# Two statistics parts and the split of the turned rows put in another order on VectorE, and one semaphore on GpSimd

## Chip, cores and metric

One core of one Trainium2 chip. The metric is the device time of one execution in microseconds (us). The kernel before was timed in 3 runs: 664.65 us median, 663.22 to 665.5 us.

## The reference

Sixteen images (3x224x224) are cut into 196 patches of 768 values, turned into tokens of 192 values by a matrix product, and put behind a class token with positions added. 128 text rows are appended, so that an image has S = 325 rows. Then come a layer norm, attention without a softmax, in which the scores are multiplied by a decay mask, a residual, a second layer norm, and a mixture of experts:

```
h = concat([cls, patches @ W.T + b]) + pos;  h = concat([h, txt])
q, k, v = split(layernorm(h) @ W_qkv + b_qkv)
h = h + ((q @ k.T) / sqrt(192) * M) @ v          # M: 0.99 ** (i - j), i >= j
x = layernorm(h);  sig = sigmoid(x @ Wg.T);  choice = sig + e_bias
the 6 best experts of choice per row, weights 2.5 * sig / sum of the 6
h + routed experts (at most 192 rows each) + shared expert
```

The layer norm needs the mean and the variance of every row, then 1/sqrt(variance + 1e-5).

## The kernel before

The kernel has two stages. The images stage takes the 16 images one after the other, 325 rows each in three tiles of 128, 128 and 69 rows. The experts stage behind it runs the shared expert and the 128 routed experts. The change lies in the images stage.

Every engine has its own queue, written out by hand; within a queue the order is fixed, and semaphores tie the queues together. In step n of the images stage several images are in work at once: image n+2 gets its tokens and first statistics, image n+1 goes through attention, image n through the second norm and the expert logits, image n-1 through the choice of experts. Steps 2 to 5, 6 to 8 and 10 to 13 are hardware loops on VectorE and ScalarE; steps 0, 1 and 9 are written out, and the last two images are written out behind the loops, in an order of their own.

TensorE in step n (`step`, its loop runs over steps 2 to 13): turn (transpose) the normed rows of image n+1 (L1160, L1163), first part of the tokens of n+2 (L1145), `query` (L1175), `value` (L1124), second part of the tokens (L1140 to L1142, split into high and low parts from image 4 on), running counts of n-1 (L1220), `score` (L1192, L1193), turn the second normed rows of image n (L1160, L1163), `attend` (L1203), `logits` (L1124). `query` waits for the low part of image n+1's turned rows from VectorE (L1537), and its fourth pass for the second part of that split (L1540). The second part of the tokens waits for `p_lo` from GpSimd (L717). `logits` waits for the second split (L1546).

VectorE in step n (`step`):

```
residual(n); residual_stats(n); split_turned(n + 1)
choose(n - 1); values(n + 1); token_rows(n + 2)
decay(n + 1); count_full(n - 1); chosen_weights(n - 1)
split_lo(n); weight_sums(n - 1); shared()
```

`residual` (L1575, L1577) adds the attention to the rows. `stats` (L1526, L1532) takes per-row statistics of three tiles, waits for its own semaphore, and aggregates them into mean and variance; `residual_stats` and `token_rows` (L1562) call it. `split_turned` (L1537, L1540) and `split_lo` (L1545, L1546) take the low part, value minus rounded value, of the turned rows that ScalarE rounded; `split_lo` waits until ScalarE has rounded both halves (`split_hi`, L825 and L826), and ScalarE for the turn on TensorE. `decay` (L1595) multiplies three score tiles by the mask; `attend` needs each. `count_full` is L1652. `chosen_weights` (L1637, three instructions, each with a read of its accumulator) writes the routing weights and their sums; `weight_sums` (L1643, L1647) waits for the sums and takes 2.5/sum. `shared` prepares a piece of the shared expert's weights (L1704, L1709, L1715, L1720).

GpSimd (`rstd_pool`, for each norm): variance + eps (`ve`, L679), minus mean (`below`, L680), then the power -0.5 (L682, one pass over 128x3 numbers), then `shift` (L684). After that of the second norm of image n it makes `p_lo` (L717) of image n+2, copies that image's text rows (L712), and does the power of its first norm. ScalarE then writes the normed rows (L835), and later `weights` (L858).

`wait_apart` puts each wait into an instruction of its own, with an increment of a semaphore that nobody reads behind it.

Of the kernel before, what the change touches and what calls it, by code (L numbers as in the profile page):

```python
# [23 lines left out]
ALU = mybir.AluOpType  # L24
# [60 lines left out]
EPS = 1e-5  # L85
# [6 lines left out]
def wait(eng, sem, value):  # L92

    if isinstance(value, int) and value <= 0:
        return
    eng.wait_ge(sem, value)


def wait_apart(eng, passed, *waits):


    for sem, v in waits:
        if not isinstance(v, int) or v > 0:
            eng.wait_ge(sem, v)
            eng.sem_inc(passed, 1)


def by_turns(n):

    return bass.ds((n % 2) * 3, 3)  # L110


def build(nc, xp, txt, wtok, wgu, wdn, wsg, wsu, wsd, w_first, c_base, c_late,
# [5 lines left out]
    with ExitStack() as ctx:  # L119
# [3 lines left out]
        def sem(name):  # L123
            return ctx.enter_context(nc.semaphore(name))
# [68 lines left out]
        h0 = sb("h0", [128, 6, D])  # L193
# [20 lines left out]
        for i, y, hiA, loA, st in ((1, y1, y1_hiA, y1_loA, y1_B), (2, y2, y2_hiA, y2_loA, y2_B)):  # L214
# [6 lines left out]
                s_rstd=sem(f"rstd{i}_ready"), s_y=sem(f"y{i}_ready"), s_T=sem(f"y{i}T_in_psum"),  # L221
                s_hi=sem(f"y{i}T_hi_ready"), s_lo=sem(f"y{i}T_split"), bankA=psum[5 if i == 1 else 3],
                bankB=psum[6 if i == 1 else 4]))
        n1, n2 = norm
# [276 lines left out]
        with nc.Block() as block:  # L501
# [172 lines left out]
            def rstd_pool(pool, c, n):  # L674

                wait_apart(pool, passed, (c["s_mv"], n + 1))
                if isinstance(n, int) and n == 1:
                    wait_apart(pool, passed, (c["s_rstd"], n))
                pool.tensor_scalar(c["ve"][:, :], c["mv"][:, :, 1], EPS, None, ALU.add)  # L679
                pool.tensor_scalar(c["below"][:, :], c["mv"][:, :, 0], -1.0, None, ALU.mult).then_inc(c["s_ve"], 1)  # L680
                wait_apart(pool, passed, (c["s_ve"], n + 1), (c["s_y"], n))
                pool.tensor_tensor(c["rstd"][:, :], c["ve"][:, :], half_neg[:, :], ALU.pow).then_inc(c["s_pow"], 1)  # L682
                wait_apart(pool, passed, (c["s_pow"], n + 1))
                pool.tensor_tensor(c["shift"][:, :], c["below"][:, :], c["rstd"][:, :], ALU.mult).then_inc(c["s_rstd"], 1)  # L684

            @block.gpsimd
            def _(pool):
# [44 lines left out]
                for n in range(2):  # L732
                    rstd_pool(pool, n1, n)
# [780 lines left out]
            def _(dve):  # L1514
# [7 lines left out]
                dve.wait_ge(base_set, 1)  # L1522

                def stats(c, h, n):
                    for t in range(3):
                        ins = dve.bn_stats(c["stats"][0:TL[t], t, :], h[0:TL[t], t, :])  # L1526
                    ins.then_inc(c["s_stats"], 1)
                    wait_apart(dve, passed, (c["s_stats"], n + 1))
                    if isinstance(n, int) and n == 1:
                        dve.wait_ge(c["s_ve"], n)  # L1530
                    for t in range(3):
                        ins = dve.bn_aggr(c["mv"][0:TL[t], t, :], c["stats"][0:TL[t], t, :])  # L1532
                    ins.then_inc(c["s_mv"], 1)

                def split_turned(n):
                    dve.wait_ge(y1_hiA_ready, n + 1)
                    dve.tensor_tensor(n1["loA"][:, 0:S], yT_A[:, :], n1["hiA"][:, 0:S].bitcast(F32),  # L1537
                                      ALU.subtract).then_inc(y1_A_split, 1)
                    dve.wait_ge(n1["s_hi"], n + 1)
                    dve.tensor_tensor(n1["st"][DB:128, 0:S], yT_B[0:DB, :], n1["st"][0:DB, 0:S].bitcast(F32),  # L1540
                                      ALU.subtract).then_inc(n1["s_lo"], 1)
# [7 lines left out]
                def token_rows(n):  # L1549
                    dve.wait_ge(tok_mm, n + 1)  # L1550
                    if isinstance(n, int) and n == 0:
                        dve.wait_ge(t1_in, 16)
                        for t in range(2):
                            ins = dve.tensor_tensor(h0[:, t, :], tok_0_ps[t], addend[:, t, :], ALU.add)
                        ins.then_inc(h0_ready, 1)
                    elif isinstance(n, int) and n == 1:
                        dve.wait_ge(t1_1_in, 16)
                        dve.tensor_tensor(h0[:, 3, :], tok_ps[:, 0:D], addend[:, 0, :], ALU.add)
                        dve.tensor_tensor(h0[:, 4, :], tok_ps[:, D:2 * D], addend_1[:, :], ALU.add).then_inc(h0_ready, 1)
                    else:  # L1560
                        dve.wait_ge(t1_in, 16 * n)
                        dve.tensor_tensor(h0[:, bass.ds((n % 2) * 3, 2), :],  # L1562
                                          tok_ps[:, 0:2 * D].rearrange("p (t c) -> p t c", t=2), addend[:, :, :],
                                          ALU.add).then_inc(h0_ready, 1)
                    if isinstance(n, int) and n < 2:
                        dve.wait_ge(text_in[n], 16)

                    wait_apart(dve, passed, (h0_ready, n + 1), (h0_txt, n - 1))
                    stats(n1, h0[:, by_turns(n), :], n)

                def residual(n):
                    dve.wait_ge(pv_mm, n + 1)
# [8 lines left out]
                def residual_stats(n):  # L1581
                    dve.wait_ge(h1_ready, n + 1)
                    stats(n2, h1, n)
# [4 lines left out]
                    dve.tensor_tensor(v_sb[0:TL[2], 2, :], pv2_ps[0:TL[2], 0:D], b_v[0:TL[2], 0, :],  # L1588
                                      ALU.add).then_inc(v_ready, 1)

                def decay(n):
                    for t in range(3):
                        r, w = TL[t], S - t * 128
                        dve.wait_ge(sc_mm, 3 * n + (3 if t else 1))
                        dve.tensor_tensor(scores[0:r, SOFF[t]:SOFF[t] + w], sc_ps[t][0:r, 0:w],  # L1595
                                          mask[0:r, SOFF[t]:SOFF[t] + w], ALU.mult).then_inc(sc_ready, 1)
# [29 lines left out]
                def choose(n):  # L1626
                    choices(n)
                    best_of(n)
                    chosen_of(n)

                def chosen_weights(n):

                    dve.wait_ge(chosen_ready, n + 1)
                    wait(dve, w_ready, n)
                    for t in range(3):
                        r = TL[t]
                        ins = dve.scalar_tensor_tensor(w_raw[0:r, t, :], sig[0:r, t, :], 1.0, chosen[0:r, t, :],  # L1637
                                                       ALU.mult, ALU.mult, accum_out=w_sum[0:r, t:t + 1])
                        ins.then_inc(wraw_ready, 1)

                def weight_sums(n):
                    dve.wait_ge(wraw_ready, 3 * n + 3)
                    dve.tensor_scalar(w_sum2[:, :], w_sum[:, :], 1e-20, 1.0 / SCALE, ALU.add,  # L1643
                                      ALU.mult).then_inc(wsum_ready, 1)
                    dve.wait_ge(wsum_ready, n + 1)
                    wait(dve, w_ready, n)
                    dve.reciprocal(w_inv[:, :], w_sum2[:, :]).then_inc(winv_ready, 1)  # L1647
# [7 lines left out]
                def step(n, shared=None):  # L1655
                    ahead = not isinstance(n, int) or n < B - 2
                    more = not isinstance(n, int) or n < B - 1
                    behind = not isinstance(n, int) or n > 0
                    residual(n)
                    residual_stats(n)  # L1660
                    if more:
                        split_turned(n + 1)
                    if behind:
                        choose(n - 1)
                    else:
                        token_rows(n + 2)
                    if more:
                        values(n + 1)
                    if ahead and behind:
                        token_rows(n + 2)  # L1670
                    if more:
                        decay(n + 1)
                    if behind:
                        count_full(n - 1)
                        chosen_weights(n - 1)
                    split_lo(n)
                    if behind:
                        weight_sums(n - 1)
                    if shared is not None:
                        shared()  # L1680

                dve.wait_ge(pool_set, 2)
                token_rows(0)
                dve.wait_ge(v_hi_set, 1)
                dve.tensor_tensor(qv_lo[:, :, MC:MC + D], raw_v, qv_hi[:, :, MC:MC + D].bitcast(F32), ALU.subtract)
                dve.wait_ge(m_hi_set, 1)
# [2 lines left out]
                dve.tensor_copy(b_q[:, 0:1], bias_ps[:, 0:1])  # L1689
                dve.tensor_copy(b_q[0:MC - 128, 1:2], bias_ps[0:MC - 128, 1:2]).then_inc(qv_lo_set, 1)  # L1690
                token_rows(1)
                split_turned(0)
                dve.wait_ge(bv_in, 16)
                values(0)
# [36 lines left out]
                with dve.Fori(2, SPLIT_AT[0]) as i:  # L1731
                    step(i, lambda: shared_lo(0, i - 2))
# [398 lines left out]
```

## Time and profile before

| | us |
|---|---|
| median of 3 runs | 664.65 |
| lowest, highest | 663.22, 665.5 |
| the profiled execution, span from the first to the last instruction | 664.2 |
| its TensorE busy, VectorE busy | 648.6, 507.6 |
| logits of step 7 begin, of step 8, of step 9 | 139.87, 154.30, 168.43 |

The profile of the one execution prints its span and no further time of its own. Read it by the stage: TensorE has work nearly all the time, so what a change brings shows only where TensorE is held back, step by step. In the rows below, L12 is line 12 of the kernel, `x3` counts instructions that are merged, and a bracket gives the idle time of the engine just before and what ended it. PEld is TensorE's weight load, which runs ahead of the product.

### The profile page before, as it was taken

The numbers are of one execution on the slowest core, as the hardware profiler recorded it, in microseconds if no ns is written. First come the engines' busy times: TensorE is split into PE (matmuls) and PEld (weight loads), VectorE is DVE, ScalarE is ACT, GpSimd is POOL, SyncE is SP. The second block draws the span as 40 slices with busy tenths as digits, with TensorE's granted clock in tenths as the row PEclk, the third lists the DMA queues.
The fourth block names the chain that finished last, engine by engine and source line by source line (L and its number), as shares of the span: only waits on it lengthen the run. The fifth ranks groups of instructions, "written<-read, shape, count | busy, mean of one in ns | idle before, by whom it ended". The sixth has DMA issues, their size and how long they took to land.

```text
span 664.2 us, 17345 instructions
## 1 busy us (share of the span) xinstructions
PE 648.6 (98%) x4837; PEld 618.0 (93%) x4838; DVE 507.6 (76%) x1552; ACT 367.5 (55%) x877; POOL 228.6 (34%) x324
## 2 busy tenths in 40 slices
PE   8999999999999999989999999999999999999997
PEld 7899899998889888879999999999999999999996
DVE  2568888888888888585878787878787878787863
ACT  1466566565566566454646464646464646464642
POOL 3223334433433310122343444343434443434340
PEclk9999999999999999999999999999999999999999
DMA  8365444535544222622546353545454545454542
GB/s 237 118 203 151 145 147 137 156 120 154 165 138 142 95 84 64 177 48 43 124 83 142 80 142 79 134 88 131 93 119 105 116 108 112 112 110 114 106 117 54
DMA packets 75188, 79.54 MB, mean 120 GB/s; under 512 B 6505, under 2 KB 67065, under 8 KB 75162
## 3 DMA queue, kind: packets, MB, share of 16 engines
q1 hardware_dynamic: 61642, 64.74, 32.8%
q0 software_dynamic: 11760, 12.31, 12.6%
q10 hardware_dynamic: 1760, 2.19, 1.2%
q8 instruction: 10, 0.16, 0.1%
q14 instruction: 16, 0.13, 0.1%
HBM read 51.91 MB, written 19.32 MB: 107 GB/s over the span
## 4 chain that ended last, share of the span: by engine, by line
PE 76%; DVE 9%; DMA 5%; issue 4%; ACT 2%; SPq 1%; POOL 1%; DVEq 1%; POOLq 0%; ACTq 0%
PE bank L1348 22%; PE bank L1313 12%; PE bank L1124 7%; PE bank L1365 7%; PE bank L1145 5%; PE bank L1175 4%; PE bank L1366 3%; PE bank L1327 2%; PE bank L1328 2%; PE bank L1329 2%; DMA h<-txt 2%; DMA down_w<-wdn 1%; DVE stats L1526 1%; DVE w_raw L1637 1%; PE bank L1203 1%
## 5 line engine op out<-in xcount | busy, mean ns | idle before, releaser
L1827 DVE TENSOR_TENSOR s_inter<-s_gate,bank 128x384 f32<-128x384 f32 (+1 forms) x112 | 60.2, 538 | 43.9 <-PE bank L1348 35.4
L1365 PE MATMUL bank<-s_dn,s_in_hi 128*128 128x384 f32 (+1 forms) x287 | 87.5, 366 | 1.0 <-DVE s_in_lo L1835 1.0
L962 ACT ACTIVATE s_gate<-bank 128x384 f32<-128x384 f32 (+1 forms) x112 | 53.2, 477 | 57.7 <-PE bank L1348 52.0
L762 POOL DMA_INDIRECT result<-y_rows,put_idx x40 | 64.1, 1602 | 54.3 <-DVE y_rows L1814 38.7
L1348 PE MATMUL bank<-all_hiA,s_hi 128*128 (+4 forms) x210 | 73.8, 351 | 2.3 <-DVE s_inter L1827 2.3
L1366 PE MATMUL bank<-s_dn,s_in_lo 128*128 128x192 f32 (+1 forms) x287 | 72.1, 251 | 0.0
L835 ACT ACTIVATE y<-h,shift,rstd 128x192 f32<-128x192 f32 (+2 forms) x96 | 45.6, 538 | 45.3 <-POOL shift L684 43.9
L1348 PE MATMUL bank<-all_B,s_lo 128*128 (+4 forms) x210 | 70.1, 334 | 0.0
L1348 PE MATMUL bank<-all_B,s_hi 128*128 (+4 forms) x210 | 70.1, 334 | 0.0
L1348 PE MATMUL bank<-all_loA,s_hi 128*128 (+4 forms) x210 | 69.9, 333 | 0.0
L1348 PE MATMUL bank<-all_hiA,s_lo 128*128 (+4 forms) x210 | 69.8, 333 | 0.0
L954 ACT ACTIVATE gate<-bank 116x192 f32<-116x192 f32 x80 | 26.5, 331 | 66.7 <-PE bank L1313 66.5
L679 POOL TENSOR_SCALAR ve<-mv 128x3 f32<-128x3 f32 x32 | 9.6, 301 | 136.8 <-DVE mv L1532 136.8
L1365 PEld LDWEIGHTS bank<-s_dn,s_in_hi 128*128 128x128 f32 (+1 forms) x287 | 53.8, 187 | 2.2 <-DVE s_in_lo L1835 1.8
L1366 PEld LDWEIGHTS bank<-s_dn,s_in_lo 128*128 128x128 f32 (+1 forms) x287 | 54.5, 190 | 0.0
L752 POOL DMA_INDIRECT x_rows<-yw_rows,get_idx x46 | 44.1, 959 | 27.1 <-POOL get_idx L748 20.1
L1835 DVE TENSOR_TENSOR s_in_lo<-s_inter,s_in_hi 128x384 fp32r<-128x384 f32 (+1 forms) x98 | 52.9, 540 | 0.7 <-ACT s_in_hi L970 0.6
L970 ACT ACTIVATE s_in_hi<-s_inter 128x384 fp32r<-128x384 f32 (+1 forms) x98 | 49.4, 505 | 3.3 <-DVE s_inter L1827 3.3
L1790 DVE TENSOR_TENSOR gu_lo<-raw_gu,gu_hi 128x928 fp32r<-128x928 f32 x42 | 46.9, 1117 | 1.0 <-ACT gu_hi L936 1.0
L1327 PE MATMUL bank<-down_hi,inter_hi 116*96 116x192 f32 x160 | 42.4, 265 | 0.0
L1313 PE MATMUL bank<-x_loA,gu_hi 128*116 128x192 f32 x160 | 42.3, 265 | 0.0
L1313 PE MATMUL bank<-x_st,gu_hi 128*116 128x192 f32 x160 | 42.2, 264 | 0.0
(236 smaller groups left out, 2121.0 us busy)
## 6 DMA issues: line engine op xcount, KB each, us to landing
raw_gu<-wgu SPq DMA_DIRECT2D x22, 464.0 KB, 3.7
raw_gu<-wgu SPq DMA_DIRECT2D x44, 232.0 KB, 5.2
patches<-xp SPq DMA_DIRECT2D x14, 588.0 KB, 4.5
down_w<-wdn SPq DMA_DIRECT2D x22, 348.0 KB
result<-s_rows POOLq DMA_DIRECT2D x12, 288.0 KB
result<-h SPq DMA_DIRECT2D x16, 192.0 KB
yw_rows<-y SPq DMA_DIRECT2D x16, 192.0 KB
all_hiA<-y_hiA SPq DMA_DIRECT2D x16, 162.5 KB, 2.6
```

The source lines that it names most:

```text
L762: pool.indirect_dma_start(acc[:, :], bass.IndirectOffsetOnAxis(ap=put_idx[:, h:h + 1], axis=0), y_rows[:, h, :], None, compute_op=ALU.add) ...
L962: act.activation(s_gate[m % 2][0:r, 0:width], up_banks(m, alone)[0][0:r, 0:width], ACT.Silu).then_inc(s_gate_ready, 1)
L970: act.activation(s_in_hi[:, m, 0:width], s_inter[m % 2][:, 0:width], ACT.Copy).then_inc(s_hi_ready, 1)
L1124: mm = pe.matmul(ps, x, w, start=i == 0, stop=i == 4)
L1313: mm = pe.matmul(ps, w, x[:, :], start=i == 0, stop=i == 4)
L1327: pe.matmul(ps, inter_hi[:, m, rows], w_hi[:, m, :], start=m == 0, stop=False)
L1348: mm = pe.matmul(ps[0:r, 0:width], w, x, start=i == 0, stop=i == 4)
L1365: pe.matmul(bank[0:r, 0:2 * D], s_in_hi[:, m, rows], s_dn[:, m, :], start=m == 0, stop=False)
L1366: pe.matmul(bank[0:r, 0:D], s_in_lo[:, m, rows], s_dn[:, m, 0:D], start=False, stop=False)
L1790: dve.tensor_tensor(gu_lo[n % 2][:, h, :], raw_gu[n % 2][:, h, :], gu_hi[n % 2][:, h, :].bitcast(F32), ALU.subtract).then_inc(gu_split, 1)
L1827: dve.tensor_tensor(s_inter[m % 2][0:r, 0:width], s_gate[m % 2][0:r, 0:width], up, ALU.mult).then_inc(s_inter_ready, 1)
L1835: dve.tensor_tensor(lo_part, s_inter[m % 2][0:r, 0:width], hi_part.bitcast(F32), ALU.subtract).then_inc(s_lo_ready, 1)
```

## The change

On GpSimd, the semaphore that says that `ve` is there is raised by `ve` itself and no longer by `below` behind it; the power waits for it. On VectorE, `stats` is parted into `tile_stats` (three instructions and the semaphore) and `row_stats` (wait, three aggregates). For steps 1 to 13 the `row_stats` of image n+2 runs inside `decay(n + 1)`, behind its first tile and ahead of the second. In the same steps `split_lo(n)` comes ahead of `chosen_weights(n - 1)`. Where the aggregates of image 1 waited for `below` of image 0, they wait for its `shift`. The orders of the other engines are as they were, and no transfer is moved.

```
@@ rstd_pool
-    pool.tensor_scalar(c["ve"][:, :], c["mv"][:, :, 1], EPS, None, ALU.add)
-    pool.tensor_scalar(c["below"][:, :], c["mv"][:, :, 0], -1.0, None, ALU.mult).then_inc(c["s_ve"], 1)
+    pool.tensor_scalar(c["ve"][:, :], c["mv"][:, :, 1], EPS, None, ALU.add).then_inc(c["s_ve"], 1)
+    pool.tensor_scalar(c["below"][:, :], c["mv"][:, :, 0], -1.0, None, ALU.mult)
     wait_apart(pool, passed, (c["s_ve"], n + 1), (c["s_y"], n))
     pool.tensor_tensor(c["rstd"][:, :], c["ve"][:, :], half_neg[:, :], ALU.pow).then_inc(c["s_pow"], 1)
@@ stats
 def stats(c, h, n):
+    tile_stats(c, h, n)
+    row_stats(c, n)
+
+def tile_stats(c, h, n):
     for t in range(3):
         ins = dve.bn_stats(c["stats"][0:TL[t], t, :], h[0:TL[t], t, :])
     ins.then_inc(c["s_stats"], 1)
+
+def row_stats(c, n):
     wait_apart(dve, passed, (c["s_stats"], n + 1))
     if isinstance(n, int) and n == 1:
-        dve.wait_ge(c["s_ve"], n)
+        dve.wait_ge(c["s_rstd"], n)
     for t in range(3):
         ins = dve.bn_aggr(c["mv"][0:TL[t], t, :], c["stats"][0:TL[t], t, :])
     ins.then_inc(c["s_mv"], 1)
@@ token_rows
-    stats(n1, h0[:, by_turns(n), :], n)
+    tile_stats(n1, h0[:, by_turns(n), :], n)
@@ decay
-def decay(n):
+def decay(n, rows_of=None):
     for t in range(3):
+        if t == 1 and rows_of is not None:
+            row_stats(n1, rows_of)
@@ step (VectorE)
             token_rows(n + 2)
+            row_stats(n1, n + 2)
...
-            decay(n + 1)
+            decay(n + 1, n + 2 if ahead and behind else None)
         if behind:
             count_full(n - 1)
-            chosen_weights(n - 1)
         split_lo(n)
         if behind:
+            chosen_weights(n - 1)
             weight_sums(n - 1)
```

In the opening, `row_stats(n1, 0)` and `row_stats(n1, 1)` follow `token_rows(0)` and `token_rows(1)` directly.

## Rows read from the trace of the kernel before

**Rows 1.** The page, first line: the span of the profiled execution.

```profile
span 664.2 us, 17345 instructions
```

**Rows 2.** Who waited for whom, 68 to 212 us: total, times, longest, in us.

```profile
POOL rstd L682 <- POOL below L680: 5.6, 20, 0.3
PEld bank L1124 <- DVE y_B L1546: 4.4, 11, 0.5
```

**Rows 3.** The chain that ended last, step 8, 141 to 155.5 us: start, length.

```profile
147.43 0.20 PE bank L1140
...
149.05 0.10 PE bank L1142
...
153.75 0.50 DVE y_B L1546
...
154.30 1.22 PE bank L1124 x9
```

**Rows 4.** Timeline of step 8, 149.2 to 157.2 us: start, length, engine, line.

```profile
150.25 0.88 DVE L1526 BATCH_NORM_STATS2 stats<-h 128x6 f32 x3 [0.26 <-DVE h L1562]
...
151.27 0.31 DVE L1532 BATCH_NORM_AGGREGATE mv<-stats 128x2 f32<-128x6 f32 x3
...
152.19 0.44 ACT L825 ACTIVATE y_hiA<-bank 128x325 fp32r<-128x325 f32 x1 [1.36 <-PE bank L1163]
...
152.53 0.42 ACT L826 ACTIVATE y_B<-bank 64x325 fp32r<-64x325 f32 x1
152.60 1.25 POOL L682 TENSOR_TENSOR rstd<-ve,half_neg 128x3 f32<-128x3 f32 x1 [0.28 <-POOL below L680]
152.62 0.28 DVE L1637 SCALAR_TENSOR_TENSOR w_raw<-sig,chosen 128x128 f32<-128x128 f32 x1
...
153.26 0.48 DVE L1545 TENSOR_TENSOR y_loA<-bank,y_hiA 128x325 fp32r<-128x325 f32 x1
...
154.03 0.19 POOL L684 TENSOR_TENSOR shift<-below,rstd 128x3 f32<-128x3 f32 x1 [0.18 <-POOL rstd L682]
154.28 0.17 DVE L1643 TENSOR_SCALAR w_sum<-w_sum 128x3 f32<-128x3 f32 x1
...
155.74 0.97 ACT L858 ACTIVATE w_rows<-w_raw,w_inv 128x128 f32<-128x128 f32 x3
```

**Rows 5.** Timeline of the turn from step 7 to step 8, 139.5 to 147.4 us.

```profile
139.84 0.17 DVE L1643 TENSOR_SCALAR w_sum<-w_sum 128x3 f32<-128x3 f32 x1
...
141.18 0.56 DVE L1575 TENSOR_TENSOR h<-bank,h 128x384 f32<-128x384 f32 x1 [0.18 <-issue]
...
142.92 0.43 ACT L817 ACTIVATE y_hiA<-bank 128x325 fp32r<-128x325 f32 x1
...
143.38 0.50 DVE L1537 TENSOR_TENSOR y_loA<-yT_A,y_hiA 128x325 fp32r<-128x325 f32 x1
...
143.98 0.19 PEld L1175 LDWEIGHTS bank<-y_hiA,qv_hi 128*128 128x128 f32 x1
...
144.03 0.49 DVE L1540 TENSOR_TENSOR y_B<-yT_B,y_B 64x325 fp32r<-64x325 f32 x1
...
144.58 0.19 PEld L1175 LDWEIGHTS bank<-y_B,qv_hi 128*128 128x128 f32 x1
...
146.26 1.00 POOL L717 TENSOR_TENSOR p_lo<-patches,p_hi 128x420 fp32r<-128x420 f32 x1
...
147.21 0.34 POOL L712 COPY h<-txt 69x192 f32 x1
...
147.32 0.14 PEld L1140 LDWEIGHTS bank<-wt_hi,p_hi 128*70 128x70 f32 x1
```

**Rows 6.** The same chain in step 9, which VectorE has written out.

```profile
161.89 0.09 PE bank L1140
...
163.49 0.28 PE bank L1220 x3
...
168.43 1.60 PE bank L1124 x15
```

More of the change, by code:

```diff
@@ L678, in rstd_pool @@
                     wait_apart(pool, passed, (c["s_rstd"], n))
-                pool.tensor_scalar(c["ve"][:, :], c["mv"][:, :, 1], EPS, None, ALU.add)
-                pool.tensor_scalar(c["below"][:, :], c["mv"][:, :, 0], -1.0, None, ALU.mult).then_inc(c["s_ve"], 1)
+                pool.tensor_scalar(c["ve"][:, :], c["mv"][:, :, 1], EPS, None, ALU.add).then_inc(c["s_ve"], 1)
+                pool.tensor_scalar(c["below"][:, :], c["mv"][:, :, 0], -1.0, None, ALU.mult)
                 wait_apart(pool, passed, (c["s_ve"], n + 1), (c["s_y"], n))
@@ L1524, in stats, with tile_stats @@
                 def stats(c, h, n):
+                    tile_stats(c, h, n)
+                    row_stats(c, n)
+                def tile_stats(c, h, n):
                     for t in range(3):
@@ L1527, in stats, with row_stats @@
                     ins.then_inc(c["s_stats"], 1)
+                def row_stats(c, n):
                     wait_apart(dve, passed, (c["s_stats"], n + 1))
                     if isinstance(n, int) and n == 1:
-                        dve.wait_ge(c["s_ve"], n)
+                        dve.wait_ge(c["s_rstd"], n)
                     for t in range(3):
@@ L1568, in token_rows @@
                     wait_apart(dve, passed, (h0_ready, n + 1), (h0_txt, n - 1))
-                    stats(n1, h0[:, by_turns(n), :], n)
+                    tile_stats(n1, h0[:, by_turns(n), :], n)
                 def residual(n):
@@ L1589, in values, with decay @@
                                       ALU.add).then_inc(v_ready, 1)
-                def decay(n):
+                def decay(n, rows_of=None):
                     for t in range(3):
+                        if t == 1 and rows_of is not None:
+                            row_stats(n1, rows_of)
                         r, w = TL[t], S - t * 128
@@ L1666, in step @@
                         token_rows(n + 2)
+                        row_stats(n1, n + 2)
                     if more:
@@ L1671, in step @@
                     if more:
-                        decay(n + 1)
+                        decay(n + 1, n + 2 if ahead and behind else None)
                     if behind:
                         count_full(n - 1)
-                        chosen_weights(n - 1)
                     split_lo(n)
                     if behind:
+                        chosen_weights(n - 1)
                         weight_sums(n - 1)
@@ L1683, in _ @@
                 token_rows(0)
+                row_stats(n1, 0)
                 dve.wait_ge(v_hi_set, 1)
@@ L1691, in _ @@
                 token_rows(1)
+                row_stats(n1, 1)
                 split_turned(0)
```

## The prediction

> **What bounds the kernel now.** I read the page first for the span, 664.2 us [rows 1]. The page prints no further time of that execution; it lies 0.45 under the median of the three runs, 664.65, so I sum against 664.2 and add the difference to the median. Then I took the table of waits over the images stage: TensorE's weight loads wait for the second split of VectorE 11 times, 4.4 us together [rows 2]. That is the wait the change is aimed at. The chain that ended last shows the same in step 8: second part of the tokens done at 149.05 + 0.10 = 149.15, then VectorE until the split at 153.75 + 0.50, then logits at 154.30, 5.15 after the tokens [rows 3]. In step 9 TensorE alone carries that stretch: tokens done at 163.49, logits at 168.43, 4.94 [rows 6]. So at most 0.21 us a step is to be had at the logits.
>
> The timelines show two more places where TensorE has nothing to spare. The first is `query`: VectorE's low part of the turned rows ends at 143.38 + 0.50 = 143.88, the query's first load starts at 143.98, and its fourth pass at 144.58, 0.06 behind the end of the second half of that split, 144.03 + 0.49 [rows 5]. VectorE comes to this split out of an unbroken run from `w_sum` at 139.84 on, and ScalarE's rounding that it needs is there at 142.92 + 0.43 = 143.35, just in time [rows 5]. Whatever makes VectorE later here makes the query later by the same amount. The second place is `p_lo`: it ends on GpSimd at 147.26, and the second part of the tokens loads at 147.32 [rows 5]; the chain prints its first product as 0.20 there [rows 3] and 0.09 where nothing is late [rows 6], a stall of 0.11. Nine of steps 2 to 13 show that stall, three do not, and step 1 has no `p_lo`.
>
> Hence one loop sets a step: low split, query, value, tokens, score, turn, ScalarE's rounding, second split, rest of VectorE, next low split. From `w_sum` at 139.84 to `w_sum` at 154.28 it takes 14.44 us [rows 4, 5].
>
> **The change part by part**, in us after 149.15, where the tokens of the step are done.
>
> 1. Second split ahead of the weighting. Before, VectorE starts `w_raw` at 3.47 (152.62), spends 0.64 on three of them up to the split's start at 153.26, and begins `w_sum` at 5.13 (154.28), 1.02 after the split's start [rows 4]. Afterwards the split would be next at 3.47 or somewhat sooner, but its data is not there: ScalarE, which has itself waited 1.36 for TensorE's turn, ends the second half of its rounding at 152.53 + 0.42 = 152.95, that is 3.80 [rows 4]. With 0.04 for the semaphore (the pass from 143.35 to 143.38 was 0.03 [rows 5]) the split starts at 3.84 and ends about 4.82, before 5.10. TensorE comes to the logits at 4.94 [rows 6], so they begin at 4.94, and 0.21 is gained there.
>
> 2. The weighting behind the split. `w_raw` used to lie over the time in which ScalarE rounded; that cover is gone. Now VectorE waits for ScalarE with nothing to do, and the 0.64 follow. `w_sum` begins at 3.84 + 1.02 + 0.64 + 0.02 (it now waits for sums written just before it) = 5.52 in place of 5.13. That is **0.39 later**. Behind it stand `w_inv`, the piece of shared weights, the residual, its statistics and the low split, all VectorE's own work with gaps of issue (0.18 ahead of the residual [rows 5]) and no wait for another engine. `w_sum` to the end of the low split takes 143.88 - 139.84 = 4.04 [rows 5] and stays so. The query is 0.39 later in every changed step, 13 of them. The 0.21 at the logits only lets TensorE reach the query sooner and wait there longer. ScalarE's `w_rows`, which need `w_inv`, start at 155.74, that is 6.59 [rows 4]; 5.52 and two short instructions come before that, so they cost nothing.
>
> 3. Aggregates between two decays. Between `tile_stats` (ends 150.25 + 0.88 = 151.13) and the aggregates (151.27) VectorE waits 0.14 for itself [rows 4]; a decay now covers that. The first score tile is ready sooner, the aggregates end later by about 0.2 (a decay tile starts some 0.4 before the next instruction, less the 0.14 and an overlap of about 0.07; an estimate). What VectorE saves, about 0.2, it waits away ahead of the split (part 1), so I take 0 for it. The later aggregates delay GpSimd's power of image n+2 by 0.2, which part 4 gives back. Where image 1's aggregates wait for a `shift`, that is in the opening, once; 0.
>
> 4. GpSimd. The power starts 0.28 behind `below` [rows 2, 4]. When it waits for `ve`, its waits can pass while `below` runs. A `COPY` on the same engine, with two such waits of its own, starts at 147.21, before `p_lo` has ended [rows 5], so I take the whole 0.28 from each power; the ends are 0 and about 0.33. For the second norm that brings `p_lo` 0.28 forward against the low split, and the 0.11 stall is gone in nine steps. For the first norm it cancels the 0.2 of part 3, and the turn ahead of the query has the 0.39 to spare anyway. Outside the stretch, the chain passes through such a power twice, in the opening and in the last image, which gives 2 x 0.28 = 0.56.
>
> Sum: 13 x 0.39 = 5.07, less 9 x 0.11 = 0.99, less 0.56: **+3.5 us**, 664.2 to 667.7, and for the median 664.65 + 3.5 = 668.1. No transfer is moved, and the experts stage just starts later. A measurement of this kernel can tell about 0.3%, 2.0 us, from no change, so this is slower.
>
> A rule that speaks against the new place of the weighting is weighed by a row. `w_raw` reads two tiles; before, it started at 152.62 beside a power that had started at 152.60 and ran 1.25, and it took its 0.28 regardless [rows 4]. So the sum holds no wait of VectorE for GpSimd. The Trainium skill, SBUF — State Buffer, section "SBUF: two separate sides", says that GpSimd and a VectorE instruction with two inputs in SBUF share a pair of ports, and that whichever starts first shuts the other out for the whole instruction. By that, `w_raw` would have waited for the power until 153.85; the trace does not agree.
>
> **The rivals.**
>
> *The wait at the logits was all there was: faster.* If the later `w_sum` were absorbed before the query, each loop step could fall to the 14.13 that step 9 takes (168.43 - 154.30 [rows 3, 6]), 0.31 less than 14.44. Over the eleven waits of rows 2 and with the 0.56, that is -4.0: 660.7. For it speaks that rows 2 name this wait and no other. Against it speak the 0.06 between the low split and the query's fourth pass, and the 0.03 of spare time ahead of the low split [rows 5]. It decides from the point where VectorE's low split ends no later than TensorE's first part of the tokens.
>
> *The delay is partly absorbed: no change.* VectorE has gaps of issue between `w_inv` and the residual, one of 0.18 [rows 5]. If that work of its queue could run while `w_raw` does, each step loses 0.21 and not 0.39: 13 x 0.21 - 0.99 - 0.56 = +1.2, 665.8. If all the 0.39 were absorbed there, -1.55: 663.1. Against it: the queue must still pass `w_sum`'s and `w_inv`'s own waits before it comes to these gaps.
>
> *GpSimd gains nothing* (its waits take as long as before): `p_lo` stalls on, +5.07, 669.7.
>
> *GpSimd holds up the weighting.* At its new place `w_raw` would begin near 4.8, where GpSimd's `shift` (0.19, at 154.03, or 4.88, before [rows 4]) also falls. If VectorE had to wait for it, up to 0.19 x 13 = 2.5 would come on top: 670.6. The row with `w_raw` beside the power speaks against it. It is what the port rule of the Trainium skill's page SBUF — State Buffer, in the same section, would make of this place.
>
> **How the numbers follow.** My forecast 0.58, with a range of its own from 666.8 to 669.6 (GpSimd's gain between nothing and 0.33, the gaps half absorbed); partly or wholly absorbed 0.20; faster 0.14; GpSimd without gain 0.05; held up at the port 0.03. Slower by over 0.3% is 0.58 + 0.05 + 0.03 = 0.66, within 0.3% 0.20, faster 0.14. The range, 663.0 to 670.0, takes in the forecast, the absorbed cases and GpSimd without gain, and leaves out the faster rival and the port.
>
> **What would show it.** Right: TensorE's loads at L1175 wait for VectorE's `y_loA` (L1537), 0.3 us or more a step; VectorE idles about 0.5 ahead of L1545 behind ScalarE's L826; the waits of logits for L1546 shrink to little; the power starts at `below`'s end; the step between logits is about 14.7. The idle time ahead of L1537, where ScalarE sets it, stays small. Wrong: a step under 14.4 us, no wait at L1175, `w_sum` less than 0.2 later after the tokens, or `p_lo` still followed at once by the tokens' loads.

## The result, and the profile after

The changed kernel takes 666.41 us in the median of 12 runs (665.14 to 668.83), the kernel before 664.70 in 12 runs beside it. The ratio is 1.0028, 95% interval 1.0015 to 1.0041: slower by 1.7 us, where +3.5 was forecast. The profiled execution after has a span of 664.1 us, no longer than the 664.2 of before [rows 1], although its images stage is longer; the rest of a kernel this size varies by as much from one execution to the next, so the total is read from the medians, and the cause from the stage.

For that I take one stretch that holds all the steps that differ: from the end of the low split (`y_loA` of `split_turned`) in step 1 to the same in step 14. Before, it is 43.07 to 229.90, 186.83 us; after, 42.95 to 231.58, **188.63 us**, +1.80.

The table of waits after, 68 to 212 us, each with total, times and longest:

```profile
DVE y_loA L1551 <- ACT y_B L826: 5.4, 10, 0.5
PEld bank L1175 <- DVE y_loA L1543: 4.6, 10, 0.6
...
PEld bank L1124 <- DVE y_B L1552: 3.1, 10, 0.3
```

Two waits are new. VectorE idles ahead of the second split (L1551) 0.5 us in each step until ScalarE has rounded, and TensorE's query (L1175) waits for VectorE's low split. The wait of the logits has shrunk from 4.4 over 11 [rows 2] to 3.1 over 10, no more.

The timeline of step 8 after, the counterpart of [rows 4]:

```profile
153.03 0.61 POOL L679 TENSOR_SCALAR ve<-mv 128x3 f32<-128x3 f32 x1 [4.48 <-DVE mv L1538]
153.14 0.40 DVE L1660 SCALAR_TENSOR_TENSOR images_full<-late,room,images_full 128x192 f32<-128x192 f32 x1
...
153.62 0.42 ACT L826 ACTIVATE y_B<-bank 64x325 fp32r<-64x325 f32 x1
...
153.92 0.88 POOL L682 TENSOR_TENSOR rstd<-ve,half_neg 128x3 f32<-128x3 f32 x1
154.07 0.50 DVE L1551 TENSOR_TENSOR y_loA<-bank,y_hiA 128x325 fp32r<-128x325 f32 x1 [0.54 <-ACT y_B L826]
...
155.11 0.29 DVE L1645 SCALAR_TENSOR_TENSOR w_raw<-sig,chosen 128x128 f32<-128x128 f32 x1
155.13 0.19 PEld L1124 LDWEIGHTS bank<-g_hi,y_hiA 128*128 128x128 f32 x1 [0.31 <-DVE y_B L1552]
...
155.86 0.17 DVE L1651 TENSOR_SCALAR w_sum<-w_sum 128x3 f32<-128x3 f32 x1
```

And the chain that ended last, the counterpart of [rows 3]: start, length.

```profile
141.30 0.18 DVE w_sum L1651
...
145.25 1.83 PE bank L1175 x10
...
148.62 0.09 PE bank L1140
...
150.13 0.10 PE bank L1142
```

The tokens are done at 150.13 + 0.10 = 150.23. ScalarE's rounding ends at 154.04, the split starts at 154.07, 3.84 after the tokens, and the logits load at 155.13, 4.90 after them, against 5.15 before. The three weightings follow, and `w_sum` begins at 155.86, 5.63 after the tokens, against 5.13. The first product of the tokens' second part is 0.09 and no longer 0.20: the stall behind `p_lo` is gone. The chain now runs through `w_sum`, the low split and the query; before, from 68 to 212 us, it came through neither `w_sum` nor the low split.

The turn from step 7 to step 8 after, the counterpart of [rows 5]:

```profile
141.30 0.17 DVE L1651 TENSOR_SCALAR w_sum<-w_sum 128x3 f32<-128x3 f32 x1
...
143.73 0.43 ACT L817 ACTIVATE y_hiA<-bank 128x325 fp32r<-128x325 f32 x1
...
144.51 0.31 DVE L1538 BATCH_NORM_AGGREGATE mv<-stats 128x2 f32<-128x6 f32 x3
...
144.74 0.46 DVE L1543 TENSOR_TENSOR y_loA<-yT_A,y_hiA 128x325 fp32r<-128x325 f32 x1
...
145.23 0.49 DVE L1546 TENSOR_TENSOR y_B<-yT_B,y_B 64x325 fp32r<-64x325 f32 x1
145.25 0.19 PEld L1175 LDWEIGHTS bank<-y_hiA,qv_hi 128*128 128x128 f32 x1 [0.43 <-DVE y_loA L1543]
...
145.78 0.19 PEld L1175 LDWEIGHTS bank<-y_B,qv_hi 128*128 128x128 f32 x1
```

ScalarE is ready at 144.16, long before the low split at 144.74, which ends at 145.20; its second half starts at once, at 145.23, and the query's fourth pass loads at 145.78, 0.58 behind the end of the first half. Before, that was 0.70 [rows 5]. The low split that follows ends at 159.50 here, 14.30 later (step 9 is written out); from step 7 to step 8 it was 14.57, where before the step was 14.44. The +1.80 is not spread evenly: from the low split of step 1 to that of step 2 it is +0.64 (15.30 against 14.66), and in the twelve steps behind that it lies between -0.13 and +0.34.

### The profile page after: what moved, and what is told of

It is laid out like the page before. It is cut to its first block, busy times and chain, and to the rows that moved or that the text cites. A ratio compares the mean times of both kernels' runs of the same rounds, so it can differ in the third digit from the quotient of the medians.

```text
span 664.1 us, 17345 instructions
## 1 busy us (share of the span) xinstructions
PE 647.4 (97%) x4837; PEld 617.1 (93%) x4838; DVE 506.3 (76%) x1552; ACT 367.4 (55%) x877; POOL 229.9 (35%) x324
## 4 chain that ended last, share of the span: by engine, by line
PE 72%; DVE 10%; issue 6%; DMA 5%; ACT 2%; SPq 1%; POOL 1%; DVEq 1%; POOLq 0%; ACTq 0%
PE bank L1348 22%; PE bank L1313 12%; PE bank L1365 7%; PE bank L1175 4%; PE bank L1124 4%; PE bank L1366 3%; PE bank L1192 2%; PE bank L1327 2%; PE bank L1193 2%; DVE stats L1530 2%; PE bank L1328 2%; PE bank L1329 2%; DMA h<-txt 2%; DMA down_w<-wdn 1%; DVE w_raw L1645 1%
## 5 line engine op out<-in xcount | busy, mean ns | idle before, releaser
L762 POOL DMA_INDIRECT result<-y_rows,put_idx x40 | 66.5, 1662 | 55.1 <-DVE y_rows L1825 39.5
L835 ACT ACTIVATE y<-h,shift,rstd 128x192 f32<-128x192 f32 (+2 forms) x96 | 45.6, 538 | 47.5 <-POOL shift L684 47.5
L679 POOL TENSOR_SCALAR ve<-mv 128x3 f32<-128x3 f32 x32 | 11.3, 354 | 148.2 <-DVE mv L1538 148.2
L1313 PE MATMUL bank<-x_st,gu_lo 128*116 128x192 f32 x160 | 42.3, 264 | 0.0
```

Source lines behind the costliest of these rows:

```text
L762: pool.indirect_dma_start(acc[:, :], bass.IndirectOffsetOnAxis(ap=put_idx[:, h:h + 1], axis=0), y_rows[:, h, :], None, compute_op=ALU.add) ...
L835: ins = act.activation(c["y"][0:r, t, 0:D], h[0:r, t, :], ACT.Identity, bias=c["shift"][0:r, t:t + 1], scale=c["rstd"][0:r, t:t + 1])
L1313: mm = pe.matmul(ps, w, x[:, :], start=i == 0, stop=i == 4)
```

## The experiments

The change has three parts: **P**, the power that waits for `ve` alone; **A**, the aggregates between two decays; **S**, the split ahead of the weighting. Every mixture of them was run.

| kernel | median, before beside it | ratio, interval | stretch |
|---|---|---|---|
| before | | | 186.83 |
| P | 663.32, 665.1 | 0.9968, 0.9952 to 0.9984 | 185.79 |
| S | 669.3, 665.1 | 1.0057, 1.0037 to 1.0077 | 190.14 |
| A | 673.68, 665.1 | 1.0130, 1.0098 to 1.0161 | 194.74 |
| P, A | 664.8, 665.1 | 0.9988, 0.9972 to 1.0004 | 187.22 |
| A, S | 668.79, 665.12 | 1.0061, 1.0043 to 1.0079 | 190.32 |
| P, S | 666.61, 665.12 | 1.0024, 1.0009 to 1.0039 | 188.64 |
| P, A, S: the change | 666.41, 664.70 | 1.0028, 1.0015 to 1.0041 | 188.63 |

**P alone.**

```
-    pool.tensor_scalar(c["below"]..., ALU.mult).then_inc(c["s_ve"], 1)
+    the increment on c["ve"]; the rest as before
```

> Only GpSimd's part of the change: the power waits for ve alone. Theory A (GpSimd's power sets p_lo, and p_lo holds the second part of the tokens by 0.11 us in nine steps; the chain passes the power twice outside): 1.0 to 1.5 us faster than before, and TensorE's first load of L1140 no longer follows p_lo's end by 0.06. Theory B (the power is off the path, its gain is only idle time): within 0.3 us of before.

2.1 us faster by the ratio. The timeline of GpSimd in this run:

```profile
144.05 0.56 POOL L680 TENSOR_SCALAR below<-mv 128x3 f32<-128x3 f32 x1
144.58 1.14 POOL L682 TENSOR_TENSOR rstd<-ve,half_neg 128x3 f32<-128x3 f32 x1
...
146.06 1.00 POOL L717 TENSOR_TENSOR p_lo<-patches,p_hi 128x420 fp32r<-128x420 f32 x1
...
151.99 0.23 POOL L680 TENSOR_SCALAR below<-mv 128x3 f32<-128x3 f32 x1
152.19 1.55 POOL L682 TENSOR_TENSOR rstd<-ve,half_neg 128x3 f32<-128x3 f32 x1
```

The power starts before `below` has ended (144.58 against 144.61; 0.28 behind it before [rows 2, 4]), `p_lo` comes 0.20 sooner (146.06, 146.26 in [rows 5], with the low split of both at 143.88), and the chain prints 0.09 for the first product behind it. Theory A holds, and the stretch, 1.04 shorter, is what it gave; the 2.1 of the whole time is more than its 1.0 to 1.5, though the interval, 1.1 to 3.2 us, takes that in. What was not expected is the power of the first norm: it takes 1.55 and no longer 1.25 [rows 4].

**S alone.**

```
     count_full(n - 1)
-    chosen_weights(n - 1)
 split_lo(n)
+    chosen_weights(n - 1)
     weight_sums(n - 1)
```

> Only the second split ahead of the weighting; GpSimd and the aggregates as before. Theory A (VectorE's later aggregates of the second norm also push GpSimd's p_lo, so that without the faster power nothing is given back): 0.4 to 0.5 us in each of 13 steps, 4.5 to 6 us slower than before. Theory B (the parts add up on their own: the whole change is 1.7 slower, and GpSimd gives nothing): 1.5 to 2 us slower. If the parts add up and GpSimd gives 1.5: about 3.2 us slower.

3.8 us slower by the ratio, the stretch +3.3. The interval, 2.5 to 5.1 us, does not part the sum of the parts (3.2) from theory A's 4.5 to 6; the stretch does, with 0.2 us a step and not 0.4 to 0.5. The step is 14.65; with P it is 14.53. So P gives 0.12 a step under S, the stall behind `p_lo`.

**A alone.**

```
 for t in range(3):
+    if t == 1 and rows_of is not None:
+        row_stats(n1, rows_of)
     ... decay tile t ...
```

> Only the aggregates between two decays. Theory A (the split and w_sum come 0.2 sooner, but the aggregates 0.2 later, and before the change ScalarE's turned rows, which hang on those aggregates through GpSimd, set the low split): 0 to 2 us slower than before, with w_sum about 0.2 sooner after the tokens. Theory B (VectorE alone sets the step, so the 0.2 counts): 2 to 2.6 us faster.

8.6 us slower by the ratio, far outside what either theory gave. The step from 1 to 2 is 16.07 (14.66 before), steps 2 to 5 are 14.37 to 14.68, and the loop steps from step 6 on 14.84, but for two, between 177 and 209 us, which are 15.85. In these two the granted clock had fallen for a time. The busy times of windows show it: us, busy time and count of TensorE, its weight loads, VectorE, ScalarE and GpSimd, then the mean granted clock, the share and the rate of DMA:

```profile
140.00:155.00 15.00, 14.25 (x113) 13.04 (x112) 11.98 (x50) 8.59 (x23) 5.27 (x10) 1.00 0.44 132
190.10:193.50 3.40, 3.28 (x13) 3.21 (x14) 1.28 (x6) 3.04 (x11) 1.66 (x4) 0.50 0.28 90
```

In the second window the clock is at the lower of its two levels, 1.2 GHz. Just before, TensorE had stood idle ahead of a turn for longer than in step 8 (1.30 against 0.74), mostly because `shift` on GpSimd had taken 0.67 in place of 0.19:

```profile
190.22 0.80 PE L1160 MATMUL bank<-ident,y 128*128 128x128 f32 x3 [1.30 <-ACT y L835]
```

Of the 2.0 us that the two steps are longer than their neighbours, 0.6 is that longer wait, and by subtraction some 1.4 are left for the clock. Why it fell there is not shown: in step 1 of the same execution TensorE stood idle for 1.60 ahead of the turn, and the clock stayed. The other 6.5 of the 7.9 us by which the stretch has grown are not the clock's. Their cause stands in the timeline of step 8:

```profile
155.74 0.86 POOL L679 TENSOR_SCALAR ve<-mv 128x3 f32<-128x3 f32 x1 [5.49 <-DVE mv L1538]
155.84 0.40 DVE L1660 SCALAR_TENSOR_TENSOR images_full<-late,room,images_full 128x192 f32<-128x192 f32 x1
...
156.17 0.28 DVE L1645 SCALAR_TENSOR_TENSOR w_raw<-sig,chosen 128x128 f32<-128x128 f32 x1
...
156.66 0.34 POOL L680 TENSOR_SCALAR below<-mv 128x3 f32<-128x3 f32 x1
...
158.71 0.55 ACT L835 ACTIVATE y<-h,shift,rstd 128x192 f32 x1 [1.96 <-POOL shift L684]
```

GpSimd's `ve`, 384 numbers, takes 0.86 where it took 0.24 before. It lies under `count_full` (L1660) and the weighting (L1645), which run in one piece behind the decays; with the aggregates 0.2 later, `ve` has moved under them. The power and ScalarE's rows follow late, and the turn of the next step waits for them. This run's table of waits has, from 68 to 212 us, TensorE's turn behind L835 with 6.4 us over 9 times, where before has no such entry in that stretch.

**P and A: the split undone.**

```
     count_full(n - 1)
+    chosen_weights(n - 1)
 split_lo(n)
-    chosen_weights(n - 1)
     weight_sums(n - 1)
```

> The whole change with the weighting put back ahead of the second split: power and aggregates stay. Theory A (the weighting's place is what costs; the other two parts help each other): 2.5 to 4 us faster than the kernel before, 661 to 662, a step about 14.2. Theory B (the weighting's place costs little, the later aggregates are what costs): no more than 1 us faster than before, or slower.

Theory B's outcome: 0.8 us faster, not apart from no change. Against P alone, A costs 1.3 us here. `ve` is at 0.86 again.

**The same with a weighting that reads one tile.**

```
-    dve.scalar_tensor_tensor(w_raw, sig, 1.0, chosen, ALU.mult, ALU.mult, accum_out=w_sum)
+    dve.tensor_scalar(w_raw, sig, 1.0, 0.0, ALU.mult, ALU.add, accum_out=w_sum)
```

> As the run with the split undone, but the weighting reads one tile in place of two (it leaves out the product with the chosen mask, so the routing weights are not masked). Theory A (a VectorE instruction with two inputs in SBUF keeps GpSimd's small instructions out): ve of the first norm falls from 0.86 to 0.5 or less, and the run is 1 to 3 us faster than the one with the split undone. Theory B (it is only that VectorE is busy): ve stays near 0.86 and the time within 0.7 us of it.

660.51 against 665.12, ratio 0.9944 (0.9922 to 0.9965); the stretch 183.05, 4.2 us less than with P and A. The two timelines of step 8, first with two tiles read, then with one:

```profile
152.33 0.86 POOL L679 TENSOR_SCALAR ve<-mv 128x3 f32<-128x3 f32 x1 [5.34 <-DVE mv L1538]
152.43 0.40 DVE L1660 SCALAR_TENSOR_TENSOR images_full<-late,room,images_full 128x192 f32<-128x192 f32 x1
...
152.76 0.28 DVE L1645 SCALAR_TENSOR_TENSOR w_raw<-sig,chosen 128x128 f32<-128x128 f32 x1
...
153.26 0.32 POOL L680 TENSOR_SCALAR below<-mv 128x3 f32<-128x3 f32 x1
```

```profile
149.55 0.61 POOL L679 TENSOR_SCALAR ve<-mv 128x3 f32<-128x3 f32 x1 [4.48 <-DVE mv L1538]
149.66 0.40 DVE L1660 SCALAR_TENSOR_TENSOR images_full<-late,room,images_full 128x192 f32<-128x192 f32 x1
...
149.98 0.27 DVE L1645 TENSOR_SCALAR_CACHE_REDUCE w_raw<-sig 128x128 f32<-128x128 f32 x1
...
150.24 0.24 POOL L680 TENSOR_SCALAR below<-mv 128x3 f32<-128x3 f32 x1
```

VectorE is as busy in both, with instructions as long (0.28 and 0.27). `ve` falls from 0.86 to 0.61, `below` from 0.32 to 0.24, and `ve` now ends about 0.2 behind the start of the weighting, soon after `count_full`, which still reads two tiles. Theory A in kind, but `ve` stays above the 0.5 that it named. `below` ends 0.93 behind the start of `ve` in place of 1.25, 0.32 sooner, and the loop steps from step 6 on went from 14.52 to 14.18. The gain, 4.3 us by the medians, was larger than expected; four early steps fell to between 13.82 and 13.95. The instruction differs in more than the tile that it no longer reads, since it is another operation too, and no run parts the two.

**A and S: the power undone.**

```
-    the increment of s_ve on c["ve"]
+    the increment of s_ve on c["below"], as before
```

> The whole change with GpSimd's power as before; aggregates and split stay. Theory A (GpSimd's faster power pays for part of the change): 1.5 to 3.5 us slower than the whole change, 668 to 670. Theory B (with the query waiting for VectorE the power has time to spare): 666 to 667.

668.79, theory A: without P the change would have lost twice as much (0.61% against 0.28%).

**P and S: the aggregates undone.**

```
     token_rows(n + 2)
+    row_stats(n1, n + 2), directly, and no longer inside decay
```

> The faster power and the split ahead of the weighting, with the aggregates back ahead of the decays. Theory A (in this order the query waits for VectorE's weighting, so what the aggregates do to the first norm's power is hidden): within 0.7 us of the whole change, 665.5 to 667. Theory B (the later aggregates cost what they cost without the split, 1.5): 664.5 to 665.2.

666.61, and the stretch within 0.01 of the change's. Theory A: where S is in, A does nothing. Both `ve` and power of the first norm differ (0.24 and 1.14 here, 0.61 and 0.88 with A), but the query waits for VectorE in both.

**P with two weightings ahead of the split, one behind.**

```
     count_full(n - 1)
+    chosen_weights(n - 1, tiles 0 and 1)
 split_lo(n)
+    chosen_weights(n - 1, tile 2)
     weight_sums(n - 1)
```

> The faster power alone, and of the three weightings two ahead of the second split and one behind it. Theory A (VectorE's idle time ahead of the split is worth two weightings): split near 3.85 us after the tokens, w_sum about 5.2, 0.5 to 2 us faster than the faster power alone, 661.3 to 662.8. Theory B (the turn ahead of the query is set by GpSimd's first power, not by the split): as the faster power alone, 663 to 663.6; theory C (any weighting behind the split costs as in the whole change): 664 or more.

664.75, ratio 0.9995 (0.9983 to 1.0008), and the loop steps 14.32 as with P alone. In the timeline of steps 8 and 9 the split does start sooner; what stays is the power:

```profile
152.94 1.55 POOL L682 TENSOR_TENSOR rstd<-ve,half_neg 128x3 f32<-128x3 f32 x1
...
153.68 0.48 DVE L1545 TENSOR_TENSOR y_loA<-bank,y_hiA 128x325 fp32r<-128x325 f32 x1
...
155.04 1.43 ACT L835 ACTIVATE y<-h,shift,rstd 128x192 f32 x3 [1.45 <-POOL shift L684]
...
156.60 0.49 PE L1160 MATMUL bank<-ident,y 128*128 128x128 f32 x3 [0.23 <-ACT y L835]
```

Logits would have let TensorE go on sooner, but the turn (L1160) waits for ScalarE's rows of the next image, 0.23 here, and those for the power of 1.55. Theory B for the steps, though the time alone lies in theory C's range. The median is 1.4 above P's, of which the stretch shows 0.4; the rest I can't place.

**P with `count_full` behind the weight sums.**

```
-    count_full(n - 1)
     chosen_weights(n - 1)
 split_lo(n)
     weight_sums(n - 1)
+    count_full(n - 1)
```

> The faster power alone, with count_full behind the weight sums in place of ahead of the weighting. Theory A (VectorE's idle time ahead of the split takes the weighting, the split starts near 3.85 after the tokens, and the power of the first norm runs beside fewer two-input instructions and is shorter than 1.55): 1 to 2.5 us faster than the faster power alone, 660.8 to 662.3. Theory B (the power stays near 1.55 and holds the turn): 663 to 663.8.

**661.77, ratio 0.9937 (0.9918 to 0.9956)**: the fastest kernel here that computes the reference, 4.2 us below the one before. Theory A. Its step 8, tokens done 148.43:

```profile
151.57 0.28 DVE L1637 SCALAR_TENSOR_TENSOR w_raw<-sig,chosen 128x128 f32<-128x128 f32 x1
151.59 1.22 POOL L682 TENSOR_TENSOR rstd<-ve,half_neg 128x3 f32<-128x3 f32 x1
...
151.82 0.42 ACT L826 ACTIVATE y_B<-bank 64x325 fp32r<-64x325 f32 x1
...
152.27 0.50 DVE L1545 TENSOR_TENSOR y_loA<-bank,y_hiA 128x325 fp32r<-128x325 f32 x1
...
153.31 0.17 DVE L1643 TENSOR_SCALAR w_sum<-w_sum 128x3 f32<-128x3 f32 x1
...
153.84 0.42 DVE L1652 SCALAR_TENSOR_TENSOR images_full<-late,room,images_full 128x192 f32<-128x192 f32 x1 [0.16 <-issue]
```

The weighting fits into the time in which ScalarE rounds (it ends at 152.27, ScalarE at 152.24), the split starts at 3.84 as in the change, and `w_sum` at 4.88 in place of 5.63. Behind the split stands `count_full` alone, partly in a gap of issue. The power is 1.22.

**Two places for one more instruction.** A 128x128 copy on VectorE, to see whether VectorE has time to spare ahead of the low split.

```
     weight_sums(n - 1)
+    dve.tensor_scalar(probe, ident, 1.0, None, ALU.mult)     # on before, and on P
...
     residual(n)
+    dve.tensor_scalar(probe, ident, 1.0, None, ALU.mult)     # on P
     residual_stats(n)
```

> The kernel before, with one more VectorE instruction (128x128, about 0.15 to 0.25 us; its result is not used) behind weight_sums in 13 steps. Theory A (p_lo hangs on VectorE's second-norm aggregates without slack): the instruction's length counts in nearly each step, 1.5 to 3 us slower than the kernel before. Theory B (the low split had 0.14 and 0.12 of slack behind ScalarE, and so has the step): 0 to 0.7 us slower.

> The faster power alone, with the same added instruction. Theory A (with p_lo earlier, ScalarE's and GpSimd's later rows set the low split, and VectorE has about 0.25 of slack): 0 to 0.7 us slower than the faster power alone, 663.3 to 664.0. Theory B (VectorE's run is unbroken, as the prediction had it): 1.5 to 3 us slower than it, 665 to 666.3.

> The faster power alone, with the 128x128 instruction of the probes (0.20 us, result not used) between the residual and its statistics, in all steps, where no gap of issue can hide it. Theory A (ScalarE's rounding, not VectorE, sets the low split, with about 0.25 us of slack for VectorE): the stretch from the low split of step 1 to that of step 14 grows by less than 0.9 us over the 185.8 of the faster power alone, and the time by 0 to 1 us. Theory B (VectorE's run is unbroken): the stretch grows by 2 us or more, and so does the time.

On the kernel before: 666.47, ratio 1.0017 (1.0003 to 1.0030), the stretch +0.47. On P, behind the weight sums: 665.19, ratio 0.9994 (0.9981 to 1.0006), the stretch +0.17. On P, ahead of the statistics: 663.85, ratio 0.9979 (0.9964 to 0.9995), the stretch -0.26. By the time alone the first lies between its two theories, the second in theory B's range and the third in theory A's; none of the three answers the question, for VectorE hardly ran longer. With the probe behind the weight sums:

```profile
154.59 0.17 DVE L1644 TENSOR_SCALAR w_sum<-w_sum 128x3 f32<-128x3 f32 x1
...
154.88 0.20 DVE L1680 TENSOR_SCALAR probe<-ident 128x128 f32<-128x128 f32 x1
...
155.18 0.56 DVE L1717 TENSOR_TENSOR s_dn<-raw_sd,s_dn  x1
```

The piece of shared weights starts 0.59 behind `w_sum`, as without the probe (154.16 to 154.76 with P alone): 0.20 us of work has vanished in a gap of issue. Ahead of the statistics it vanished as well, in the time in which they wait for the residual's own semaphore: they start 0.40 behind the residual's second instruction, 0.38 without it. The median of the second probe, 1.9 above P alone, doesn't go with its stretch, and that stays open. The question itself is answered by the trace of the kernel before, which the next section reads.

## Why the prediction was right or wrong

*What bounds, and the direction.* The query took over as the place where TensorE waits, 10 times in 10 steps, and the kernel is slower by 0.28%. The interval, 1.0015 to 1.0041, lies on the slower side but does not clear the 0.3% that I had called the limit. The time is within the range, which was wide enough to take in the absorbed cases too, and outside the forecast's own 666.8 to 669.6.

*Part 1, the split.* The split starts as forecast, 3.84 behind the tokens, held by ScalarE. The logits came at 4.90 against a forecast of 4.94, but that is luck. I had taken 4.94 as the time at which TensorE itself gets there, from step 9, where the chain names TensorE alone. The timeline of that step shows TensorE's load of the logits idle for 0.30 until the second split. The products of `attend` follow each other by 0.16, and the first of the logits starts 0.28 behind the last of them (168.10, 168.38), so TensorE was held by 0.12 there too. After the change it is held by 0.13 in step 8 (154.84, 155.13), where before it was 0.22 (153.92, 154.30). The split sets the logits in all of these, 0.05 behind its end. That is why their wait did not shrink to little, as I had written, but from 0.4 to 0.3 each.

*Part 2, the weighting.* The step is the right one: S alone, and S with P, put it on the stretch with +3.3 and +2.9 (188.64 - 185.79). But the term was mis-sized, in two ways that pull apart. `w_sum` comes 0.50 later in the loop and not 0.39, since `w_raw` starts behind the split's end (155.11) where before the split had overlapped it, and the three take 0.75 until `w_sum`. And the sentence that failed is the one by which `w_sum` to the end of the low split takes 4.04 "and stays so". It took 3.90 (141.30 to 145.20). What was wrong is the unbroken run of VectorE ahead of the low split. The table of waits of the kernel before, 68 to 212 us, has an entry that I had passed over:

```profile
DVE y_loA L1537 <- ACT y_hiA L817: 0.7, 3, 0.3
```

The timelines of step 8 and step 9 before, one line of each, show the same; in step 9 VectorE was idle for 0.29:

```profile
143.05 0.31 DVE L1532 BATCH_NORM_AGGREGATE mv<-stats 128x2 f32<-128x6 f32 x3
...
157.82 0.50 DVE L1537 TENSOR_TENSOR y_loA<-yT_A,y_hiA 128x325 fp32r<-128x325 f32 x1 [0.29 <-ACT y_hiA L817]
```

Before, ScalarE's first half came at 143.35 and VectorE started the low split at 143.38 [rows 5], 0.33 behind the start of its aggregates (143.05); in steps 4 to 14 it always starts 0.03 behind ScalarE. After the change, where ScalarE is early, it starts 0.23 behind its own aggregates in every step (144.51, 144.74), and takes 0.46 in place of 0.50. I had read "just in time" as no slack; it was ScalarE that set the time. The same held for the second half of that split, 0.15 behind the first before, 0.03 after, which is the 0.12 that the query's fourth pass won.

From step 7 to step 8 that makes +0.50 - 0.14 - 0.12 - 0.11 (the stall) = +0.13: 14.57 against 14.44, and not 14.72. The slack differs from step to step, from nothing in steps 1 and 2 to 0.40 behind step 8, the last of a loop. Over the 13 steps `w_sum` comes later by 6.8 in all; of that the low split wins back 2.7, the fourth pass 1.2, and the missing stall 1.1, which leaves the +1.8. The term of 13 x 0.39 = 5.07 thus measured 2.9.

The rival of the partly absorbed delay gave 665.8, the nearest to the measured time, but that too is luck: it put the absorption into the gaps of issue behind `w_inv`, and these are still there after the change (0.21 at 141.90, 0.18 at 142.63).

*Part 3, the aggregates.* Taken at 0. In the whole change that is right (P and S against all three: 188.64, 188.63). By itself it is wrong by far: +1.3 with P, +8.6 alone. What I had not seen is that the aggregates set when GpSimd's small instructions run, and beside which instructions of VectorE.

*Part 4, the power.* The start at `below`'s end and the missing stall came as forecast, and P alone shortens the stretch by 1.04, where the sum had 0.99. The 0.56 outside the stretch no run settles: P alone is worth 2.1 by the ratio, 1.1 more than its stretch, but the whole change is 1.7 slower where its stretch has grown by 1.8.

*The port.* The prediction found that VectorE doesn't wait for GpSimd, and it doesn't: `w_raw` took 0.27 to 0.32 in every run. It did not look for the other way round. GpSimd waits for VectorE, `ve` with 0.24, 0.61 and 0.86, the power with 0.88 to 1.56, depending on what runs beside. The Trainium skill, SBUF — State Buffer, section "SBUF: two separate sides", names a VectorE instruction with two inputs in SBUF as one that contends with GpSimd for a shared pair of ports; the run with one tile read agrees (0.86 to 0.61, -4.3 us). By the same section of the Trainium skill, whichever of the two starts first has the pair for its whole instruction. The trace does not bear that out, as far as the spans on GpSimd go, which are rough: `w_raw` started 0.02 behind the power and wasn't held [rows 4], and with A alone `ve` started 0.10 ahead of `count_full` and still took 0.86.

*The faster rival* needed the delay absorbed before the query; somewhat more than half of it was (3.9 of 6.8).

## What to carry to other kernels

When a producer ends just as its consumer starts, ask which of the two waited: "just in time" may be slack on one side, and then a delay on the other costs less than its length. When an instruction that waits for another engine is put ahead of the work that used to fill that wait, the engine stands idle in it; the better move was to take out of that place only what doesn't fit (here `count_full`, 4.2 us faster than before), and leave what does. Before moving work on VectorE, look at what GpSimd runs beside it, since a part that costs nothing in one mixture cost 8.6 us in another.

## What the runs showed that was not expected

- GpSimd's `ve`, an instruction over 128x3 numbers, took from 0.24 to 1.02 us, its power from 0.88 to 1.56, with what VectorE ran beside it; the weighting on VectorE kept its length within 0.05.
- An added VectorE instruction of 0.20 us cost 0.02 or less, both behind `w_inv`, where the profile has a gap of issue of 0.21, and between the residual and its statistics, where it started 0.07 ahead of the end of the one and the other 0.08 ahead of its own.
- With A alone the granted clock was at 1.2 GHz from 190.1 to 193.5 us, and two steps were longer for it.
